# First mixture of experts: per-tile first-layer weights loaded from DRAM into three buffers instead of copied from a resident table

## The diff under test

The resident table `w1x` and its one load of 2,322 KB at the start go. For each tile SyncE reads the tile's class and loads the two experts' weights (128 partitions x 2 rows of 2,064 bytes, 528 KB) from DRAM into one of three buffers, once both ReLUs of the tile three before have read it. In SyncE's queue this load stands ahead of the load of the same tile's rows (in the first six tiles, behind it). VectorE copies nothing.

```diff
+NW = 3
...
-        wts = sb("wts", [P, (E + 1) * WB + (E + 1) * FF])
-        w1x = wts[:, 0:(E + 1) * WB].rearrange("p (e f) -> p e f", e=E + 1)
-        w2x = wts[:, (E + 1) * WB:(E + 1) * (WB + FF)].rearrange("p (e c d) -> p e c d", e=E + 1, c=FC)
+        wts = sb("wts", [P, ntok])
+        w2x = wts[:, 0:(E + 1) * FF].rearrange("p (e c d) -> p e c d", e=E + 1, c=FC)
...
-        wc = [lay(part(2 * WB), "p (e f) -> p e f", e=2) for _ in range(2)]
+        wc = [lay(part(2 * WB), "p (e f) -> p e f", e=2) for _ in range(NW)]
...
+        w1_v = w1b.rearrange("e d f -> d e f")
...
-            sp.dma_start(w1x, w1b.rearrange("e d f -> d e f")).then_inc(we_in, 16)
...
+            def load_class(k, u):
+                c = sp.value_load(tcls[0:1, bass.ds(k, 1)], min_val=0, max_val=E - 1)
+                sp.dma_start(wc[u % NW], w1_v[:, bass.ds(c, 2), :]).then_inc(e_wc[u % NW], 16)
+
             for u in range(NU):
                 sp.dma_start(xsb[u], xs_v[u]).then_inc(e_ld[u], 16)
+                if u >= NW:
+                    sp.wait_ge(e_r0.sem, e_r0.at(u - NW, 1))
+                    sp.wait_ge(e_r1.sem, e_r1.at(u - NW, 1))
+                load_class(u, u)
             with sp.Fori(1, NI) as i:
                 for u in range(NU):
+                    sp.wait_ge(e_r0.sem, e_r0.at(i * NU + u, 1 - NW))
+                    sp.wait_ge(e_r1.sem, e_r1.at(i * NU + u, 1 - NW))
+                    load_class(i * NU + u, u)
                     sp.wait_ge(e_sc[u], i * 16)
                     sp.dma_start(xsb[u], xs_v[bass.ds(i * NU + u, 1)].rearrange("k p r -> (k p) r")).then_inc(e_ld[u], 16)
...
-            def class_weights(k, b):
-
-                c = dve.value_load(tcls[0:1, bass.ds(k, 1)], min_val=0, max_val=E - 1)
-                v.tensor_copy(wc[b], w1x[:, bass.ds(c, 2), :]).then_inc(e_wc.sem, 1)
-
...
-                if copy:
-                    dve.wait_ge(e_r0.sem, e_r0.at(k, 1))
-                    dve.wait_ge(e_r1.sem, e_r1.at(k, 1))
-                    class_weights(k + 2, b)
...
-            def hidden0(k, ku):
+            def hidden0(k, ku, loads):
                 b = ku % 2
                 pe.wait_ge(e_xs.sem, e_xs.at(k, 1))
-                pe.wait_ge(e_wc.sem, e_wc.at(k, 1))
+                pe.wait_ge(e_wc[ku % NW], ((loads - 1) * (NU // NW) + ku // NW + 1) * 16)
```

More of the change, by code:

```diff
@@ L270, in two_layers @@
         e_sc = [sem(f"e_sc{u}") for u in range(NU)]
-        e_wc = signal("e_wc")
+        e_wc = [sem(f"e_wc{w}") for w in range(NW)]
         e_T = signal("e_T")
@@ L353, in two_layers @@
         NI = NTL // NU
-        W_ALL, WB_ALL, WE_ALL = 16 * 8, 16 * 7, 16 * 3
+        W_ALL, WB_ALL, WE_ALL = 16 * 8, 16 * 7, 16 * 2
+        w1_v = w1b.rearrange("e d f -> d e f")
         @block.sync
@@ L591, in tile0 @@
                 for c in range(FC):
-                    r = av_(hs[b][:, c, :], banks[2 + 2 * b][:, c * P:(c + 1) * P], ACT.Relu, bias=wc[b][:, 0, FF + c:FF + c + 1])
+                    r = av_(hs[b][:, c, :], banks[2 + 2 * b][:, c * P:(c + 1) * P], ACT.Relu, bias=wc[u % NW][:, 0, FF + c:FF + c + 1])
                 r.then_inc(e_r0.sem, 1)
@@ L943, in silu0, with tile0 @@
                 v.scalar_tensor_tensor(gout[u], the[b], 1.0, ye[b], ALU.add, ALU.mult).then_inc(e_g.sem, 1)
-            def tile0(k, u, first=False, copy=True):
+            def tile0(k, u, first=False):
                 b = u % 2
@@ L948, in tile0 @@
                 for c in range(FC):
-                    r = v.tensor_scalar(hs[b][:, FC + c, :], banks[3 + 2 * b][:, c * P:(c + 1) * P], wc[b][:, 1, FF + c:FF + c + 1], 0.0, ALU.add, ALU.max)
+                    r = v.tensor_scalar(hs[b][:, FC + c, :], banks[3 + 2 * b][:, c * P:(c + 1) * P], wc[u % NW][:, 1, FF + c:FF + c + 1], 0.0, ALU.add, ALU.max)
                 r.then_inc(e_r1.sem, 1)
@@ L960, in _ @@
             last_biases0()
[L961 to L966, removed]
             for u in range(NU):
@@ L972, in _ @@
             for u in range(NU):
-                tile0(NTL - NU + u, u, copy=(u < NU - 2))
+                tile0(NTL - NU + u, u)
             outputs0(NTL - 1, 1)
@@ L1323, in rows_T1 @@
                 nc.tensor.transpose(banks[0][:, b * P:(b + 1) * P], xsb[ku][:, 0:P], ident[:, :]).then_inc(e_T.sem, 1)
-            def hidden0(k, ku):
+            def hidden0(k, ku, loads):
                 b = ku % 2
                 pe.wait_ge(e_xs.sem, e_xs.at(k, 1))
-                pe.wait_ge(e_wc.sem, e_wc.at(k, 1))
+                pe.wait_ge(e_wc[ku % NW], ((loads - 1) * (NU // NW) + ku // NW + 1) * 16)
                 for e in range(2):
                     for c in range(FC):
-                        last = mm(banks[2 + 2 * b + e][:, c * P:(c + 1) * P], wc[b][:, e, c * P:(c + 1) * P], xsT[b], start=True, stop=True)
+                        last = mm(banks[2 + 2 * b + e][:, c * P:(c + 1) * P], wc[ku % NW][:, e, c * P:(c + 1) * P], xsT[b], start=True, stop=True)
                     last.then_inc(e_h.sem, 1)
@@ L1349, in tile0 @@
                 if left >= 1:
-                    hidden0(k + 1, (u + 1) % NU)
+                    hidden0(k + 1, (u + 1) % NU, loads + (u + 1) // NU)
                 if left >= 2:
@@ L1357, in _ @@
             rows_T1(1, 1, 1)
-            hidden0(0, 0)
+            hidden0(0, 0, 1)
             for u in range(NU):
```

## The program it belongs to

```python
h = jnp.mod(x_flat[:, :TOP_K].sum(axis=1).astype(jnp.int32), E)      # E = 8, TOP_K = 2
sel = jnp.stack([h, jnp.mod(h + 1, E)], axis=1)
...
w = jnp.any(sel == e, axis=1).astype(x.dtype) / TOP_K
y = jnp.maximum(x_flat @ W1e + b1e, 0.0) @ W2e + b2e                 # 128 -> 512 -> 128
acc + w[:, None] * y
```

## The kernel as it stood

| | us |
|---|---|
| median of three runs | 1277.12 (1276.79 to 1277.51) |
| span of the profiled execution | 1281.3 |
| first stage (loads, routing, sequence mixer) | 0 to about 228 |
| first mixture | about 228 to 502 |
| second layer | about 502 to the end |
| VectorE's copy `work<-wts` 128x1032, line 933 | 72 of 699 ns, 50.3 busy |

### One profiled run, no edit

One profiled execution on the slowest core, in us unless ns is written; L12 is line 12 of the kernel. 1 busy time (PEld: TensorE's weight loads), 2 busy tenths in 40 slices (PEclk: granted clock), 3 DMA queues, 4 the chain that ended last, 5 costly groups with the idle time before them and its releaser, 6 DMA issues.

```text
span 1281.3 us, 20807 instructions
## 1 busy us (share of the span) xinstructions
PE 999.4 (78%) x5708; PEld 739.4 (58%) x5709; DVE 1099.7 (86%) x1755; ACT 639.3 (50%) x1674; POOL 712.2 (56%) x455
## 2 busy tenths in 40 slices
PE   1577887899999995187887787888779878878872
PEld 0244454899999995144554455556455545545552
DVE  7689998566666664999999999999999999999992
ACT  1245555344344432065556565555656565665651
POOL 0366663122222223645767677676767766677675
PEclk9789999899999998588989998898899799988986
DMA  9930000111111113200000000000000000000000
GB/s 242 234 101 25 25 25 9 28 36 36 36 33 35 31 36 86 58 1 1 1 9 8 8 0 8 8 3 5 8 8 0 8 8 8 0 8 8 1 9 16
DMA packets 56638, 38.77 MB, mean 30 GB/s; under 512 B 4617, under 2 KB 52115, under 8 KB 56609
## 3 DMA queue, kind: packets, MB, share of 16 engines
q1 hardware_dynamic: 52256, 29.99, 10.1%
q0 software_dynamic: 4352, 8.43, 2.1%
HBM read 21.03 MB, written 17.90 MB: 30 GB/s over the span
## 4 chain that ended last, share of the span: by engine, by line
DVE 46%; PE 24%; issue 21%; SPq 3%; DMA 2%; POOL 2%; DVEq 1%; ACT 1%; POOLq 0%; ACTq 0%
DVE work L1045 14%; PE bank L1331 10%; PE bank L1342 10%; DVE work L1012 10%; DVE work L1016 4%; PE bank L1261 2%; DMA xs<-work 2%; DVE work L1035 2%; SPq L370 1%; DVE s_all L982 1%; DVE work L1132 1%; DVE work L1113 1%; DVE work L1020 1%; DVE st_all L763 1%; DVE work L892 1%
## 5 line engine op out<-in xcount | busy, mean ns | idle before, releaser
L472 POOL TENSOR_TENSOR work<-work 128x2048 f32<-128x2048 f32 x64 | 260.8, 4075 | 75.0 <-ACT work L662 75.0
L1371 PE MATMUL bank<-work,l_sb 128*128 128x512 f32 x512 | 278.1, 670 | 25.1 <-ACT work L636 24.9
L486 POOL TENSOR_TENSOR work<-work 128x512 f32<-128x512 f32 x128 | 165.2, 1290 | 71.7 <-ACT work L643 70.1
L1261 PEld LDWEIGHTS bank<-l_sb,wts 128*128 128x128 f32 x1024 | 145.5, 207 | 65.6 <-issue 47.5
L454 POOL DMA_INDIRECT gs<-work x72 | 71.0, 986 | 201.3 <-DVE work L943 197.0
L1045 DVE TENSOR_REDUCE work<-work 128x128 f32<-128x2048 f32 x48 | 178.1, 3711 | 3.3 <-POOL work L472 3.3
L1371 PEld LDWEIGHTS bank<-work,l_sb 128*128 128x128 f32 x512 | 96.5, 209 | 119.3 <-issue 58.9
L643 ACT ACTIVATE work<-bank,work 128x128 f32<-128x128 f32 x512 | 146.9, 379 | 19.9 <-PE bank L1261 19.9
L1012 DVE TENSOR_TENSOR work<-bank,work 128x2048 f32<-128x2048 f32 x64 | 146.0, 2281 | 2.2 <-issue 2.1
L1261 PE MATMUL bank<-l_sb,wts 128*128 128x128 f32 x1024 | 145.6, 289 | 2.1 <-ACT work L643 2.1
L1016 DVE TENSOR_REDUCE work<-work 128x256 f32<-128x2048 f32 x64 | 145.4, 2271 | 0.0
(11 more groups left out here) (170 smaller groups left out, 1777.8 us busy)
## 6 DMA issues: line engine op xcount, KB each, us to landing
xs<-work SPq DMA_DIRECT2D x8, 580.5 KB, 14.7
work<-xs SPq DMA_DIRECT2D x72, 64.5 KB
x_all<-in_x SPq DMA_DIRECT2D x8, 512.0 KB, 7.2
wts<-gs SPq DMA_DIRECT2D x8, 512.0 KB, 7.2
out<-wts SPq DMA_DIRECT2D x16, 256.0 KB, 2.3
wts<-in_w1b SPq DMA_DIRECT2D x1, 2322.0 KB, 18.6
l_sb<-in_l SPq DMA_DIRECT2D x3, 512.0 KB
gs<-work POOLq DMA_INDIRECT x72, 2.3
```

The costliest lines, as they stand in the source:

```text
L472: nc.gpsimd.tensor_tensor(av[t % 2].rearrange("p (g h d) -> p g h d", g=H, h=H), a_b, v_b, ALU.mult).then_inc(b_av.sem, 1)
L486: nc.gpsimd.tensor_tensor(y[p], y[p], ysc[e % 2], ALU.add).then_inc(b_ya.sem, 1)
L1261: last = mm(dst[:, j * P:(j + 1) * P], src[:, j * P:(j + 1) * P], rhs, start=True, stop=True)
L1371: mm(banks[4 + k % 2][:, :], l_sb[n - 1][:, e, :], xT[p] if n == 1 else h1s[e % 2], start=True, stop=True).then_inc(b_h.sem, 1)
```

## Timing with the edit

New time over old: 1.0108, so slower.

The time rose from 1277.32 to 1292.37 us (medians of four runs each, 15.0 us apart). The ratio estimated from the runs is 1.0108 (95% interval 1.0096 to 1.0120), about 14 us. (The ratios in this document are estimates from all runs, not quotients of the medians beside them.) The span of the profiled execution went from 1281.3 to 1289.6 us.

What follows compares the result with a forecast made beforehand. The prediction took TensorE as the limit where the change acts, at 3.68 us a tile. Its terms: 1277.1 + 1.8 (mixture start) - 2.3 (scatter wait) - 0.6 = 1276.0 us, range 1272.5 to 1288.0.

Steps and rivals of the forecast that it cites:

- the copies on VectorE cost nothing: Mixture loop: 72 copies of 699 ns, 50 us of VectorE busy time, lie off the path; removing them gains nothing.
- the weight loads themselves keep up: Mixture loop: 528 KB a tile lands in 3.2 us, hidden by three buffers with nearly 8 us, at 144 GB/s demand.
- the loop would therefore lose nothing: Mixture loop: TensorE stays the limit at 3.68 us a tile, with the weight loads hidden.
- The way to slower that was named: Mixture loop: row loads queue behind 528 KB; transposes 0.5 us a tile late make about 1312 us; slower overall had 0.27.
- The early term: Before the mixture: 2,322 KB leave a saturated queue, shortening a scatter wait from 4.77 to 2.5 us: -2.3 us.
- The further 0.6 us: Early on: the sum's last deduction, -0.6 us; the text says only perhaps a little more if the fill lands sooner.
- The start of the mixture: First tile: first weights come after the first rows in one queue, so hidden layer 0 starts 1.5 to 2 us later: +1.8.

## Review

### Why the prediction was wrong

1276.0 us was forecast, in a range of 1272.5 to 1288.0, with 0.40 on an unchanged time, 0.33 on faster and 0.27 on slower; the measured time was 1292.37, outside the range, and 15 us above the kernel before instead of 1 below it. Point by point:

- **That the copies on VectorE cost nothing: right.** VectorE's busy time in 100 us of the loop fell from 62.71 to 42.22 us. With the rows issued ahead of the weights, the loop without copies took 264.5 us, between the 264.2 and 265.6 us that two executions of the kernel before took; without the first 32 matmuls, which start at the lower clock, all three took 259.6.
- **That the weight loads themselves keep up: right.** The 528 KB (516 of 1,024 bytes) landed 3.5 us after issue at the median, against an estimate of 3.2, and with the row loads issued first TensorE was busy for the whole of 100 us at 180 GB/s.
- **That the loop would therefore lose nothing: wrong, and this is the step that failed.** The prediction asked only when the weights are needed, and, for the rows, when their transpose is. The main cause is what stands behind that transpose in TensorE's queue: the wait for the rows of tile k+2 is followed by the read of the class of tile k, which the second-layer matmuls need for their addresses. Rows issued behind the weights landed 3.1 us after their issue at the median, in the tile looked at 0.9 us ahead of the end of the first-layer matmuls. That was enough for the transpose, but the read and the register arithmetic then took another 0.9 us, and the first second-layer weight load was no longer hidden: 2.05 us instead of 1.79 for such a run, with up to 0.4 us of idle time ahead of it. TensorE's weight loads idled 10.1 us ahead of the second layer, 27 times, and the loop grew by 11.6 to 13.0 us, by 12.5 without its first 32 matmuls. With the rows loaded ahead of the weights and all the traffic kept, the time was 1278.38 us beside 1278.26 for the kernel before (ratio 1.0009, 0.9998 to 1.0019). With the rows as late as ever and the class read moved ahead of the wait, it was 1280.27 (ratio 1.0023, 1.0011 to 1.0036).
- **The way to slower that was named, a row load queued behind 528 KB: the right place, the wrong mechanism.** It took the transpose as what the rows must be in time for and priced a delay of 0.5 us a tile at 1312 us. The rows were late for the transpose itself once in the profiled execution, by 0.9 us. With the class read moved ahead, the loop on rows that landed just as late lost 1.1 us instead of 12.5, its first 32 matmuls left aside; the cause of the 1.1 stays open.
- **The early term, 2.3 us won by a shorter wait for a scatter: right.** From the fill to the first row load it took 176.3 us in two executions of the kernel before and 173.6 to 174.1 us in four with the change. The scatter wait on the chain, 4.77 and 5.15 us before, was 2.59 us or gone. That the load of 2,322 KB did it is argued, not shown: no run put it back alone. The further 0.6 us that the sum takes off in case the fill of the row table lands sooner was worked out from nothing, and no run shows it: the fill landed at 52.0 and 48.9 us in two executions of the kernel before and at 47.9 to 49.0 in four with the change.
- **The start of the mixture, 1.8 us lost: too small.** From the first row load to the first first-layer matmuls it took 3.2 us before, and 5.4 to 7.5 us in the four executions with the change: 2.2 to 4.3 us. The prediction's own terms (1.76 us for the rows, 1.4 of transfer, 0.7 of issue) have the first weights land 3.9 us after the first row load's issue, which is 0.7 us later than the 3.2, not 1.5 to 2. They landed 6.7, 4.8 and 5.2 us after it in the three executions in which the trace has it: the weights' issue came 1.4 us behind the rows' in the first two (1.8 in the third, where another row load stood between), and their load took 5.3 us from issue to landing in the first and 3.4 in the others. Why it differs is not shown. The rows of tile 1, which in the first two stand behind these weights and are transposed ahead of the first matmuls, landed only 0.2 us behind them.

The sum by what was measured in the profiles: 2.7 us won early, 4.2 lost at the start and 11.6 to 13.0 in the loop make 13 to 15 us, beside the measured 14 to 15.

The Trainium skill, in "Perfetto Trace Analysis", section "Tensor Engine Instruction (MATMUL, LD_WEIGHTS)", has an instruction wait for its semaphores in a wait queue, while the sequencer is already ready to decode the next one. By that the class read could have gone on during the wait for the rows; the trace shows that it did not: it started at 318.5 us, 0.1 us after the rows had landed and 0.8 us ahead of their transpose, where in the kernel before it started 1.9 us ahead of the transpose. Whether the transpose's own matmul, which stands between the waiting weight load and the read, held it up is not shown.

### What to carry to other kernels

When a load is added to a queue, look at what now lands later behind it, and ask for each such load not when its data is used but which wait it ends, and what stands behind that wait in the waiting engine's program. In this kernel a register read and its address arithmetic, 0.9 us, cost nothing while TensorE's queue ran ahead and came onto the path as soon as a wait ahead of them ended less than about 1 us before the queued work did. So issue small loads that are ready early ahead of large ones that wait for a buffer, and read registers ahead of waits.

### What the runs showed that was not expected

- "Issue" in the chain was, here, a late load: rows that landed 0.6 to 1.0 us before TensorE ran out of queued work still cost up to 0.42 us of "issue" and made the run behind 2.05 us instead of 1.79, and neither the chain nor the list of waits names the load there.
- 516 KB (of 1,024 bytes) of weights a tile, 171 to 180 GB/s in all, left TensorE's reads and its clock alone: 1.79 us a first-layer run, granted clock 1.00, class reads at 302 to 303 ns, beside 1.79 us, 1.00 and 302 ns with 35 GB/s.
- The start of the mixture varied between executions: with the loads in the same order, the first weights landed 3.4 us after their issue in one and 5.3 us in another, and the rows behind them in 3.15 and 5.04 us.
